# Context's layout in SBUF with the head outside, an earlier rounding of x2 on VectorE, and another order of ScalarE's copies of q

## The edit

Context's two addends are read from PSUM with the head outside and the row inside, 16 rows at a time, and lie in `xn` in that order; VectorE's 32x32 transpose then reads `xn` in memory order, as it writes. VectorE does `evac` of the fifth unit (u = 4) after the norm of x1 and the low part of x2, not before them. ScalarE does the third of the copies of q's low part after the high part of x2, with the fourth.

```diff
@@ VectorE, step
-                x3 = xn.rearrange("p (t h) -> p t h", h=32)
+                x3 = xn.rearrange("p (h t) -> p h t", t=32)
                 for k in range(2):
                     dve.wait_ge(S["c_cross"], 2 * j + k + 1)
                     tt = slice(16 * k, 16 * k + 16)
-                    v.tensor_tensor(x3[:, tt, :], pair[:, tt, 0, :], x3[:, tt, :], ALU.add).then_inc(S["c_both"], 1)
+                    v.tensor_tensor(x3[:, :, tt], pair[:, tt, 0, :].rearrange("p t h -> p h t"), x3[:, :, tt], ALU.add)\
+                        .then_inc(S["c_both"], 1)
                 dve.wait_ge(S["c_both"], 2 * j + 2)
-                v.transpose(pT.rearrange("p (h d) -> p h d", d=32),
-                            xn.rearrange("p (t h) -> p h t", h=32)).then_inc(S["ctxT"], 1)
+                v.transpose(pT, xn).then_inc(S["ctxT"], 1)
...
                     v.tensor_tensor(kT2[:, 1, :], kvT, kT2[:, 0, :], ALU.subtract).then_inc(S["k_lo"], 1)
-                    dve.wait_ge(S["k_lo"], j + 2)
-                    evac(j + 1, 4)
                 if make:
                     dve.wait_ge(S["x2t_ps"], j + 1)
                     norm_apply(j + 2, (s + 2) % 3, mv1, rs1, "rstd1", "xn1")
                 split_lo(j, x2T, "x2_hi", "x2_lo")
                 if more:
+                    dve.wait_ge(S["k_lo"], j + 2)
+                    evac(j + 1, 4)
                     evac(j + 1, 5)
@@ ScalarE
+            def cross_context(n):
+                for k in range(2):
+                    act.wait_ge(S["ctx_ps"], 2 * n + k + 1)
+                    tt = slice(16 * k, 16 * k + 16)
+                    a.activation(xn.rearrange("p (h t) -> p h t", t=32)[:, :, tt],
+                                 pair[:, tt, 1, :].rearrange("p t h -> p h t"), ACT.Copy).then_inc(S["c_cross"], 1)
...
-                cross(j, "ctx_ps", xn, "c_cross")
+                cross_context(j)
                 if more:
                     place_q_hi(j + 1)
                     place_q_lo(j + 1, (0, 1))
                     act.wait_ge(S["biased"], 3 * j + 5)
                     a.activation(kT2[:, 0, :], kvT, ACT.Copy).then_inc(S["k_hi"], 1)
-                    place_q_lo(j + 1, (2,))
                 hi_of(j, x2T, "x2t_ps", "x2_hi")
                 if more:
-                    place_q_lo(j + 1, (3,))
+                    place_q_lo(j + 1, (2, 3))
```

More of the change, by code:

```diff
@@ L838, in hi_of, with cross_scores @@
                 a.activation(xT[:, 0, :, :].rearrange("p k t -> p (k t)"), ps_t[:, :], ACT.Copy).then_inc(S[done], 1)
-            def cross(n, ready, dst, done):
+            def cross_scores(n):
                 for k in range(2):
-                    act.wait_ge(S[ready], 2 * n + k + 1)
+                    act.wait_ge(S["scores"], 2 * n + k + 1)
                     tt = slice(16 * k, 16 * k + 16)
-                    a.activation(dst.rearrange("p (t g) -> p t g", g=32)[:, tt, :], pair[:, tt, 1, :], ACT.Copy)\
-                        .then_inc(S[done], 1)
+                    a.activation(prob.rearrange("p (t g) -> p t g", g=32)[:, tt, :], pair[:, tt, 1, :], ACT.Copy)\
+                        .then_inc(S["s_cross"], 1)
+            def cross_context(n):
[4 more added lines that the diff above has]
+                                 pair[:, tt, 1, :].rearrange("p t h -> p h t"), ACT.Copy).then_inc(S["c_cross"], 1)
             def high_q(n):
@@ L915, in exponential @@
             def exponential(j):
-                cross(j, "scores", prob, "s_cross")
+                cross_scores(j)
                 place_v_hi(j, (0, 1))
```

## The computation

```python
# h: (64, 96, 1024), from _L0_tok_ref and _L0_txt_ref
q, k, v = (x @ w.T + b for each)               # x = layernorm(h), reshaped to (B, S, H=32, D=32)
scores = jnp.einsum('bshd,bstd->bsht', q, k) / np.sqrt(D)   # 32 x 32 for each row
context = jnp.einsum('bsht,bstd->bshd', softmax(scores), v).reshape(B, S, E)
h = h + context
x2 = layernorm(h)
h = h + x2 @ W_base.T + moe_lora(x2, gate_W, A, B)          # top 2 of 8 experts, rank 8
```

## Where the time went without the edit

| What | us |
|---|---|
| Time, median of 3 (lowest to highest) | 2528.7 (2528.62 to 2529.46) |
| Profiled execution: its own time | 2529.38 |
| Profiled execution: span | 2527.6 |
| PE busy / DVE busy / ACT busy / POOL busy | 2421.4 / 1901.5 / 1431.9 / 637.3 |
| PE busy in 300 to 700 us (text tiles), of 400 | 394.63, clock 1.00 |
| PE busy in 1500 to 1900 us (computed tiles), of 400 | 399.41, clock 1.00 |

### One profiled run, no edit

The page is one execution under the profiler, slowest core; times in us unless marked ns, Lnnn a source line. Parts: engine busy times, 40 slices in busy tenths (PEclk is TensorE's granted clock), DMA queues, the critical chain, the costliest instruction groups (busy, mean ns, idle before and its releaser), DMA issues.

```text
span 2527.6 us, 44646 instructions
## 1 busy us (share of the span) xinstructions
PE 2421.4 (96%) x18052; PEld 1256.8 (50%) x18052; DVE 1901.5 (75%) x2724; ACT 1431.9 (57%) x1584; POOL 637.3 (25%) x700
## 2 busy tenths in 40 slices
PE   3689999999999999999999999999999999999996
PEld 1245555555555555555555555555555555555553
DVE  6677777777777777777777777777778777877775
ACT  4756666665654555555545554655465546554653
POOL 1014544441102321132113211322132212221200
PEclk9799999999999999999999999999999999999998
DMA  7000000000000000000000000000000000000000
GB/s 307 1 17 22 21 34 30 21 21 32 23 20 29 12 15 12 20 12 15 12 20 12 15 12 20 12 15 12 18 13 15 12 14 17 15 12 12 16 9 18
DMA packets 21781, 60.71 MB, mean 24 GB/s; under 512 B 2928, under 2 KB 11248, under 8 KB 20720
## 3 DMA queue, kind: packets, MB, share of 16 engines
q1 hardware_dynamic: 19440, 51.89, 5.4%
q0 software_dynamic: 2304, 8.39, 1.0%
HBM read 32.75 MB, written 27.53 MB: 24 GB/s over the span
## 4 chain that ended last, share of the span: by engine, by line
PE 72%; DVE 14%; issue 9%; ACT 3%; POOL 2%; DMA 1%; DVEq 0%; POOLq 0%; ACTq 0%
PE pj L1000 58%; PE ps_a L1008 4%; PE ps_t L994 3%; PE ps_t L986 2%; DVE area L514 2%; DVE stat L494 2%; PE ps_a L1009 2%; PE pj L1132 1%; PE ps_a L1111 1%; DVE area L712 1%; POOL area L401 1%; DVE area L595 1%; DVE area L519 1%; DVE area L715 1%; DVE area L691 1%
## 5 line engine op out<-in xcount | busy, mean ns | idle before, releaser
L1000 PE MATMUL pj<-area 128*128 128x512 f16 x9216 | 2037.6, 381 | 24.7 <-DVE area L595 17.0
L1000 PEld LDWEIGHTS pj<-area 128*128 128x128 f16 x9216 | 892.6, 98 | 1084.4 <-issue 47.3
L401 POOL TENSOR_TENSOR area<-area,smax 128x1024 f32<-128x1024 f32 x48 | 91.8, 1912 | 1282.4 <-DVE smax L676 1282.4
L860 ACT ACTIVATE area<-d_hi 32x1024 f16<-32x1024 f16 x384 | 403.2, 1050 | 7.2
L860 ACT ACTIVATE area<-area 32x1024 f16<-32x1024 f16 x380 | 400.6, 1054 | 9.3
L514 DVE STREAM_TRANSPOSE area<-pj 128x512 f32<-128x512 f32 x288 | 307.8, 1070 | 23.7 <-PE pj L1000 15.7
L519 DVE SCALAR_TENSOR_TENSOR area<-area,biasT 128x1024 f32<-128x1024 f32 x144 | 205.7, 1428 | 5.2
L845 ACT ACTIVATE area<-ps_a 128x512 f32<-128x512 f32 x192 | 114.4, 597 | 162.8 <-PE ps_a L1009 162.8
L655 DVE SCALAR_TENSOR_TENSOR area<-pj,fac,area 128x512 f32<-128x512 f32 x96 | 67.7, 746 | 175.8 <-PE pj L1132 175.7
L924 ACT ACTIVATE hsT<-ps_a 128x128 f16<-128x128 f16 x47 | 13.0, 277 | 317.5 <-PE ps_a L1127 317.5
L1008 PEld LDWEIGHTS ps_a<-area 128*128 128x128 f16 x3072 | 177.7, 96 | 15.4 <-issue 7.8
(11 more groups left out here) (177 smaller groups left out, 2202.3 us busy)
## 6 DMA issues: line engine op xcount, KB each, us to landing
out_rows<-area SPq DMA_DIRECT2D x48, 512.0 KB, 2.6
area<-in_wq SPq DMA_DIRECT2D x2, 2048.0 KB, 13.4
area<-in_wk SPq DMA_DIRECT2D x2, 2048.0 KB, 24.5
area<-in_wv SPq DMA_DIRECT2D x2, 2048.0 KB, 33.3
area<-in_wb SPq DMA_DIRECT2D x2, 2048.0 KB, 41.6
area<-in_craw SPq DMA_DIRECT2D x32, 128.0 KB, 2.1
power_tables<-area SPq DMA_DIRECT2D x8, 288.0 KB, 2.1
area<-power_tables SPq DMA_DIRECT2D x32, 72.0 KB, 1.9
```

The source lines that it names most:

```text
L401: g.tensor_tensor(out=p3, in0=p3, in1=srec[:, :, None].broadcast_to([P, 32, 32]), op=ALU.mult) .then_inc(S["pnorm"], 1)
L860: a.activation(diag[q, part, :, q], src[q, :].rearrange("p (t b) -> p t b", b=32), ACT.Copy)\
L1000: ins = t.matmul(dst, xT[:, x, k, :], w[:, k, y, HALF * half:HALF * (half + 1)], start=(k == 0 and a == 0), stop=(stop and k == KC - 1 and ...
```

## A guess before measuring

TensorE was taken to bound the kernel; 10 us from text steps, 7 us from computed steps and a microsecond at the last tile were written as 16 us, 15 taken: 2513.5 us, range 2508 to 2525 us.

## Measured

The kernel now needs 0.88% less time.

The changed kernel takes 2506.0 us (median; 2505.7 to 2507.9), against 2528.7 us before: 22.6 us less, a ratio of 0.9912 with a 95% interval of 0.9898 to 0.9926. The forecast was 2513.5 us with a range of 2508 to 2525 us, so the direction was right and the gain, 22.6 us for the 15.2 us forecast, lies outside the range.

What follows compares the result with a forecast made beforehand.

Steps and rivals of the forecast that it cites:

- its one hole in a step: TensorE, ahead of x1's transposes: waits for x2's low part, 0.25 us lost at a computed tile, 0.6 us at a text tile.
- the computed tiles: Sum's term for the 32 computed steps: 0.23 us gained in each, 7 us in all.
- The evacuation that was put off: VectorE's evacuation of 1.08 us, moved behind the subtraction: claimed to end about a microsecond ahead of the product needing its buffer.
- The transpose: VectorE's transpose of context, read in memory order: claimed to take 1.25 us for 1.97, so 0.72 us less.
- the hole at the text tiles: Sum's term for about 14 text steps: 0.6 to 0.8 us gained in each, 10 us in all.
- the single text hole that it read: TensorE's wait ahead of x1's transposes at one text tile, read as 0.43 + 0.17 = 0.6 us.
- the hole closes in every step: Ahead of x1's transposes: x2's low part comes up to 1.8 us earlier, where 0.6 us are enough.
- the sum itself: Whole kernel: 10 us text, 7 us computed, a microsecond at the end; written as 16 us, of which 15 taken.
- the last tile: The last tile's chain, where TensorE does wait: claimed to be a microsecond shorter.
- The rival of the prediction: Strided PSUM reads double context's copies (0.60 us) and additions (0.67 us): about 2538 us; chance of slower 0.07.

## Afterwards

### Why the prediction was wrong in size and right in its cause

**The cause, as forecast.** The prediction said that TensorE bounds the kernel, that its one hole in a step lies ahead of x1's transposes, which wait until VectorE has subtracted x2's high part, and that the change brings this subtraction up to 1.8 us earlier, by more than the hole. That is what was measured, but for one step (tile 13, below). The subtraction ends 1.79 us earlier at a computed tile, counted from the start of TensorE's product ahead of the transposes, and a step takes 50.37 us for 50.66 us at the computed tiles, 48.40 us for 48.88 to 49.39 us at the tiles 1 to 12, from the table ("text"). TensorE is busy for 400.00 us of 400. The evacuation that was put off ended 2.35 us before the product that needs its buffer began, where about a microsecond had been forecast. With the new layout alone, which shortens a transpose on VectorE by 0.72 us, the kernel took 2510.3 us; with the two new orders alone, which take no work off VectorE, 2509.0 us; both together 2506.0 us against 2528.7 us. ScalarE's half of the new orders, which the prediction counted on to let x2's high part keep up, was worth 0.88 us in tiles 1 to 8 and nothing at the computed tiles. The gains of 18.7 and 20.0 us do not add to 22.6 us because both fill the same hole. A reduction of 1.21 us more on VectorE in each step of the changed kernel cost 3.7 us for 57 us of work. The Trainium skill says the same of where to look, in "Perfetto Trace Analysis", Optimization Strategy: find the gaps on the engine that should be saturated and what each of them waits for. The trace agrees: VectorE's 36 us less of busy time were worth only what fell into TensorE's gap.

**The step that failed is the size of that hole**, in the sum of the gain: 10 us were put down for the text tiles and 7 us for the computed ones, where the steps show 12.0 and 8.9 us. The five points below say why.

**The transpose, as forecast.** It was to take 1.25 us for 1.97 us, once it reads its input in memory order; it took 1.246 us. The Trainium skill, "Vector Engine (DVE) Microarchitecture Reference", Measured stream behaviour on trn2, has an operand that hops between far regions at every element cost about 0.65 cycle per element more, and more than that where the steps are small. For 1024 elements at the page's 0.96 GHz that is an estimate of 0.7 us or more; the steps here are 128 bytes, and the trace agrees with 0.72 us.

**What missed, first: the hole at the text tiles, worth 1.2 us.** The prediction took 0.6 to 0.8 us for each of 14 text steps, 10 us, from 5.4 us of idle time in 400 us. That idle time is what is left after the modelled ends of the matmuls, which reach 0.16 to 0.17 us into what follows; the prediction had added that piece at the single text hole that it read (0.6 us), and left it out of this term. Nor did it count that transposes that had to be waited for take 0.05 us longer to hand over. With both counted, the eight early steps lost 0.97 us each, tiles 9 to 12 some 0.5 to 0.6 us. Tiles 1 to 12 gave 10.0 us and step 0 gave 0.25 us, where 13 steps at 0.7 us make 9.1 us.

The holes are larger where GpSimd makes its tables just when VectorE normalises: the normalisation of x2 took 1.07 us in each of tiles 1 to 8 and 0.81 us in each tile after them. GpSimd and VectorE of the kernel before, in tile 4:

```profile
350.10 3.99 POOL L284 TENSOR_TENSOR area<-angles,const_sb 128x288 f32<-128x288 f32 x4
```

```profile
350.24 1.07 DVE L502 TENSOR_SCALAR area<-area,mv,rs 128x1024 f32<-128x1024 f32 x1 [1.14 <-POOL rs L379]
...
356.97 0.80 DVE L502 TENSOR_SCALAR area<-area,mv,rs 128x1024 f32<-128x1024 f32 x1
```

The same operations in tile 10, with GpSimd idle:

```profile
646.14 0.81 DVE L502 TENSOR_SCALAR area<-area,mv,rs 128x1024 f32<-128x1024 f32 x1 [1.14 <-POOL rs L379]
...
652.58 0.73 DVE L502 TENSOR_SCALAR area<-area,mv,rs 128x1024 f32<-128x1024 f32 x1
```

L502 is the normalisation of x2 (first row) and of x1 (second row), both ahead of the subtraction. Together they differ by 0.33 us, most of the 0.40 us between the two holes. The Trainium skill, "SBUF — State Buffer", Who interferes with whom, lets a `tensor_scalar` in a two-port mode contend with GpSimd, the later one waiting for the whole instruction of the other. The longer rows fit a contention, but a shorter one: 0.26 us more, where GpSimd's four instructions took 3.99 us, 1.0 us each; the measured rows decide. No run here moved GpSimd's work away, so the cause stays argued.

**Second: tile 13, not seen, worth 1 us more than a step of its kind.** It took 50.60 us before, 2.2 us over the 48.40 us of a step without a hole. GpSimd already makes the operands for the first computed tile there, and TensorE does not yet have the matmuls that use them. VectorE's rows beside GpSimd's are longer: its subtractions L693 and L524 took 2.00 and 1.66 us there for 1.23 and 1.17 us in tile 11 (that GpSimd causes it was not tested). TensorE waited twice:

```profile
795.53 1.09 PE L994 MATMUL ps_t<-const_sb,area 128*128 128x128 f32 x8 [0.55 <-DVE area L502]
796.52 5.35 PE L1000 MATMUL pj<-area 128*128 128x512 f16 x24
803.02 1.09 PE L994 MATMUL ps_t<-const_sb,area 128*128 128x128 f32 x8 [1.15 <-DVE area L507]
```

The change saved 1.68 us in it. The prediction's "the hole closes in every step" did not hold here: x1's transposes still wait 0.19 us by the profile, and the step takes 48.92 us, 0.52 us more than 48.40 us. It is the one tile at which layout and orders both count: with one of them it took 49.89 and 49.61 us, with both 48.92 us.

**Third: the computed tiles, 8.9 us for 7 us.** The sum took 0.23 us a step, though the prediction had read 0.25 us from the rows, and rounded 32 x 0.23 = 7.4 us to 7. Each but the last of the 32 gained 0.29 us: the start of the transposes 0.24 us earlier, and 0.05 us in their quicker hand-over.

**Fourth: the sum itself.** The prediction's terms were 10, 7 and 1 us, which is 18 us, and it wrote 16 and took 15. Added rightly they give 2510.7 us, inside the range, and the measured time lies 4.7 us below that: 3.9 us from the first three points and 1.4 us that are not the hole's, less 0.7 us at the last tile. With the holes rightly sized as well, the sum would have come to 2507 us, below the range that was given.

**Fifth: the last tile, 0.3 us for 1 us.** The wait of TensorE there, ahead of x2's transposes, fell by 0.65 us (8.22 to 7.57 us), but the product behind it took 11.04 us for 10.70 us. PE before and after:

```profile
2505.43 1.97 PE L994 MATMUL ps_t<-const_sb,area 128*128 128x128 f32 x8 [8.22 <-DVE area L502]
...
2511.20 10.70 PE L1000 MATMUL pj<-area 128*128 128x512 f16 x45
```

```profile
2481.80 1.97 PE L1001 MATMUL ps_t<-const_sb,area 128*128 128x128 f32 x8 [7.57 <-DVE area L502]
...
2487.57 11.04 PE L1007 MATMUL pj<-area 128*128 128x512 f16 x45
```

After these waits the product begins at a granted clock of 0.50, the lower of its two levels. In its first 3 us the mean granted clock was 0.72 before and 0.61 after, and 1.00 in the 3 us behind them, so it ran at the lower level for 1.7 and 2.3 us. In all six kernels its time is 9.86 us and half of what it spent at the lower level, within 0.01 us. How long that was does not follow from the wait: with the two orders alone, and with VectorE's order alone, the wait stayed 8.22 us and the product took 10.50 and 11.49 us. So the shorter transpose is worth the 0.65 us of the wait, and the 0.34 us lost behind it are the clock's later return, for which no run here shows a cause.

**What is left.** Step 0 and the tiles from 1 on account for 21.2 us of the 22.6 us. The remaining 1.4 us (2.1 us between the two profiled executions) lie in the start, ahead of every changed line, where TensorE came to the same point between 142.90 and 144.99 us in six kernels' profiles. That the change has no part in it was not tested.

**The rival of the prediction** was that context's reads of PSUM, now with a stride of 256 bytes, would double ScalarE's copies and VectorE's additions. They took 598 and 670 ns, for 597 and 669 ns, so that it played no part.

### What to carry to other kernels

Where one engine is at 99% in the steady part, measure the distance from start to start of its groups in one step and hold it against the same groups where nothing is waited for; the idle time and the waits of a profile miss what the modelled ends cover (the waits listed 9.1 us in tiles 1 to 45 here, where 20.7 us were to be had). Then multiply by each kind of step, not by one sample: the early tiles from the table, the later ones, tile 13 and the computed ones lost 0.97, 0.6, 2.2 and 0.29 us. Two fixes of one hole are worth little more than the better of them, and what is left over is slack for further work.

### What the runs showed of the hardware that was not expected

- Reading PSUM with 256 bytes from element to element, in float32, cost ScalarE and VectorE nothing at 512 elements (598 for 597 ns, 670 for 669 ns), while VectorE's 32x32 transpose of SBUF lost 0.72 us over 1024 elements at 128 bytes from element to element.
- Eight 128x128 float32 transposes on TensorE handed over to the next group 0.05 us later (0.93 for 0.88 us) when they had waited, with the granted clock at 1.00 in both.
- A product of 45 matmuls that began at a granted clock of 0.50 took 10.50 to 11.49 us in six kernels, 9.86 us and half of the 1.3 to 3.3 us that it ran at that level.
